# Sparse products of a graph network: three resident groups spread evenly among the streamed slices, two parts of chunks handed on one by one, sums by nodes on two halves of TensorE

## The chip, the cores and the metric

One core of a Trainium2 chip runs the kernel. The metric is the device time of one execution in microseconds (us). Three runs of the kernel before took 1620.92, 1623.40 and 1623.53 us; the median is 1623.4 us.

## What is computed

The reference is four graph layers over 3125 nodes with 64 features and 103125 edges, each followed by a residual sum and a layer norm. What matters here is that everything behind the first layer is a product of one fixed sparse matrix, 3125 by 3125, with a node table `x`:

```
def spmm(x): return segment_sum(x[src] * edge_weight[:, None], dst, num_segments=n)
x = _layernorm(x + L0(x))                        # gather and sum over typed edges
x = _layernorm(x + [agg(x)/deg, x] @ W.T + b)    # agg: the same sum with counts for weights
x = _layernorm(x + spmm(x))
u1 = spmm(x); u2 = spmm(u1); u3 = spmm(u2); u4 = spmm(u3)
feats = [u2, |u1-u2|, |u3-u2|, |u2-u4|, |u4-u3|, ...]
x = _layernorm(x + prelu(feats @ fc_w.T + bias))
```

So there is one product with the matrix of counts and then five with the matrix of weights, each of which needs the result of the one before it.

## The kernel before, in words

The nodes are held as 25 chunks (`CH`) of 125 (`PC`) nodes, a chunk's nodes on the partitions and its 64 features along the free dimension. While the first layer runs (gathers on GpSimd, one-hot matmuls on TensorE, up to about 1105 us of the span), TensorE also builds the two dense matrices, and they are stored in DRAM (`weights_t`, `counts_t`). A matrix is cut by target nodes into 9 groups (`GROUPS`) of three blocks of 125 columns, the last of one block, and by source chunks into 5 slices (`CG`) of 5 chunks each. A full slice is 937.5 KB, a slice of the last group 312.5 KB. In SBUF there is a ring of five slices, filled and emptied slice by slice, and room for three groups that stay (`RES`).

**A product** (TensorE's loop over `k`, L1483 to L1493, with `column_group`, L1445 to L1455) goes through the groups in `ORDER`: 3, 0, 4, 1, 5, 2, 6, 7, 8. Groups 0, 1 and 2 are resident, the others come through the ring. Each chunk of a slice is one float32 matmul (L1454), recorded as two instructions: the chunk of `x` is stationary (128 rows, 64 columns), 375 columns of the slice move, and even chunks sum to the lower 64 PSUM partitions, odd chunks to the upper 64. When a group is through, ScalarE copies its sums into `y_t` (L730), where features lie on the partitions, the even chunks' sum below and the odd chunks' sum above. `by_nodes` (L1460 to L1466) then turns the sums back: for each of the 25 chunks a matmul (L1465) with 128 columns of `y_t` stationary and two identity matrices on top of each other moving, 64 columns. It does chunks 0 to 15 (`FIRST`) ahead of group 8 and the nine others after it. VectorE copies the node sums from PSUM into `cur` (L1187, L1189), ScalarE copies `cur` to a place of its own (L767), and the next product begins when all of `cur` is there (`x_ready`). Behind the counts product and behind the first weights product there is a norm in place of the copy (L1164 to L1173 and `norm`, L1091 to L1105), with each VectorE step over all 25 chunks (1600 elements), the square and the root on ScalarE.

**Loads.** SyncE issues them (`load`, `keep`, `load_product`, L513 to L545). A ring slot is loaded again when TensorE has used it. The three resident groups are loaded during the first product, group by group ahead of the streamed group that comes next: R0, S3, R1, S4, R2, S5, S6, S7, S8.

**The end.** After the fifth product VectorE makes the four differences and their absolute values (L1177, L1180, two at a time), TensorE transposes them in 14 turns of up to four chunks (L1515) and multiplies (L1521, `fc_t` moving), ScalarE copies between the two (L774), VectorE adds the bias (L1200), applies the prelu (L1203, L1204), adds `x` (L1205) and does the last norm, and SyncE stores the result in two transfers (L549).

```
for p, g in enumerate(ORDER):
    if g == GROUPS - 1:
        by_nodes(k, ident2[:, :], 0, FIRST)
    if p in STREAMED: column_group(gg, p, cur, ring, ...)
    else:             column_group(gg, p, cur, resident[:, CG * g:CG * g + CG, :], GB, ...)
by_nodes(k, ident2[:, :], FIRST, CH).then_inc(node_put, 1)
```

## Time and profile before

| what | value |
|---|---|
| median of 3 runs | 1623.4 us (1620.92 to 1623.53) |
| the profiled execution's own time | 1624.14 us |
| its span | 1622.4 us |
| first layer and matrices | up to about 1105 us |
| counts product, norms ahead of the first weights product | to 1150.4 us |
| five weights products with what lies between them | 1150.4 to 1568.0 us |
| differences, last matmuls, norm, store | 1568.0 to 1622.4 us |

The times of the trace are microseconds from the start of the span. A row of the timeline gives the start, the length, the engine and line, the operation and its tiles, how many instructions it merges, and in brackets how long the engine had been idle before it and what ended that. PEld is TensorE's loading of stationary operands, SPq the issue of transfers by SyncE.

### The profile page before, as it was taken

How to read it: one execution, taken by the hardware profiler on the slowest of the kernel's cores; microseconds unless marked ns; L12 is line 12 of the kernel's file. 1: busy time of each engine (PE TensorE's matmuls, PEld its weight loads, DVE VectorE, ACT ScalarE, POOL GpSimd, SP SyncE). 2: the span in 40 equal slices, each digit the busy share in tenths (PEclk: the TensorE clock that was granted, in tenths of full speed). 3: DMA queues.
4: the chain of work that ended last, by engine and by line, in shares of the span. 5: the costliest groups of instructions: out<-in, count | busy, mean ns of one | idle time of the engine just before them, and what ended most of it. 6: DMA issues, size and time to landing. Idle time of an engine off the chain costs nothing.

```text
span 1622.4 us, 27166 instructions
## 1 busy us (share of the span) xinstructions
PE 1267.0 (78%) x7594; PEld 914.9 (56%) x7595; DVE 856.9 (53%) x3124; ACT 786.7 (48%) x1595; POOL 800.0 (49%) x842
## 2 busy tenths in 40 slices
PE   6587776777777777777677774998697999999994
PEld 3376665666666666666566663555344555555564
DVE  4787778878687787868687772222202000000033
ACT  4487777878687787878687871000001000000001
POOL 2477777777777777777777777760000000000000
PEclk9799999999899998989898895899798999999996
...
GB/s 284 132 68 127 121 97 116 105 118 122 106 132 115 119 106 106 124 112 115 115 136 102 114 106 200 326 395 322 420 372 276 296 324 307 328 304 326 305 158 20
...
## 3 DMA queue, kind: packets, MB, share of 16 engines
...
## 4 chain that ended last, share of the span: by engine, by line
PE 39%; POOL 18%; DMA 14%; issue 10%; DVE 9%; ACT 4%; SPq 2%; DVEq 1%; ACTq 1%; POOLq 0%
POOL body L604 18%; PE ps L1454 18%; PE ps L1330 7%; DMA body<-rel_rows,body 7%; DMA body<-weights_t 5%; PE ps L1421 5%; PE ps L1340 3%; ACT body L699 2%; DVE body L957 2%; PE ps L1465 2%; DVE body L953 2%; SPq L487 2%; DVE body L965 1%; PE ps L1521 1%; PE ps L1228 1%
## 5 line engine op out<-in xcount | busy, mean ns | idle before, releaser
L604 POOL DMA_INDIRECT body<-rel_rows,body x806 | 787.8, 977 | 245.9 <-issue 239.8
L1330 PE MATMUL ps<-body 128*128 128x175 f32 (+5 forms) x2418 | 493.3, 359 | 188.3 <-ACT body L699 170.9
L1330 PEld LDWEIGHTS ps<-body 128*128 128x128 f32 (+1 forms) x2418 | 382.6, 174 | 267.1 <-issue 215.7
L699 ACT ACTIVATE body<-body 128x175 f32<-128x175 bf16 (+3 forms) x808 | 327.6, 477 | 143.0 <-DVE body L957 134.1
L1454 PE MATMUL ps<-body 128*64 128x375 f32 (+1 forms) x2250 | 365.3, 463 | 33.9 <-DVE body L1105 23.5
L1454 PEld LDWEIGHTS ps<-body 128*64 128x64 f32 x2250 | 180.4, 136 | 215.3 <-issue 143.4
L1340 PE MATMUL ps<-body 128*128 128x65 f32 x1612 | 224.7, 286 | 58.2 <-DMA body<-rel_rows,body 54.9
L1340 PEld LDWEIGHTS ps<-body 128*128 128x128 f32 x1612 | 212.6, 205 | 84.5 <-issue 70.9
L957 DVE TENSOR_SCALAR body<-body 128x175 bf16<-128x175 f32 (+3 forms) x808 | 238.3, 355 | 0.7 <-issue 0.5
L692 ACT COPY body<-ps 128x950 f32 x203 | 197.4, 972 | 65.1 <-DVE body L933 64.7
L965 DVE TENSOR_SCALAR body<-body 128x128 f32<-128x128 f32 x806 | 180.1, 300 | 82.5 <-PE ps L1340 80.7
L730 ACT COPY y_t<-ps 128x375 f32<-128x375 f32 (+1 forms) x45 | 20.2, 449 | 368.9 <-PE ps L1454 368.9
L953 DVE TENSOR_SCALAR body<-body 128x128 f32<-128x128 f32 x808 | 181.2, 302 | 25.3 <-issue 21.9
L1187 DVE COPY body<-ps 128x1024 f32<-128x1024 f32 x4 | 4.9, 1224 | 310.3 <-PE ps L1454 310.3
L932 DVE TENSOR_TENSOR body<-body,ps 128x50 f32 x203 | 49.9, 246 | 156.6 <-PE ps L1330 152.0
L933 DVE COPY body<-ps 128x475 f32 x203 | 131.8, 649 | 0.1
L703 ACT CAST body<-body 128x512 bf16<-128x512 f32 x202 | 121.8, 603 | 0.0
L693 ACT COPY body<-ps 128x475 f32 x203 | 113.8, 561 | 0.0
L1421 PE MATMUL ps<-body 128*64 128x375 f32 (+1 forms) x450 | 84.9, 485 | 0.2 <-issue 0.2
L1421 PEld LDWEIGHTS ps<-body 128*64 128x64 f32 x450 | 35.0, 141 | 36.0 <-issue 29.9
L757 ACT COPY y_t<-ps 128x375 f32<-128x375 f32 (+1 forms) x9 | 4.0, 449 | 94.9 <-PE ps L1421 94.9
L1170 DVE TENSOR_TENSOR x<-ps,body 128x1600 f32<-128x1600 f32 x1 | 1.8, 1823 | 84.5 <-PE ps L1465 84.5
...
## 6 DMA issues: line engine op xcount, KB each, us to landing
body<-weights_t SPq DMA_DIRECT2D x140, 937.5 KB, 8.0
weights_t<-body SPq DMA_DIRECT2D x120, 312.5 KB
counts_t<-body SPq DMA_DIRECT2D x120, 312.5 KB
body<-counts_t SPq DMA_DIRECT2D x40, 937.5 KB, 8.9
...
body<-weights_t_last SPq DMA_DIRECT2D x25, 312.5 KB, 5.5
weights_t_last<-body SPq DMA_DIRECT2D x5, 312.5 KB
```

The costliest lines, as they stand in the source:

```text
L604: pool.indirect_dma_start(out=gathered[:, b % 2, G * k + s, 0:F], out_offset=None, in_=y_dram[:, :], in_offset=bass.IndirectOffsetOnAxis(a ...
L692: act.copy(stage[:, :, :, bass.ds(q + 1, FW - 1)], frame)
L699: last = act.activation(key_w[:, b, KO[s]:KO[s] + KW[s]], key_b[:, b, KO[s]:KO[s] + KW[s]], ACT.Copy, scale=e_stage[:, half, s0 + s, 2:3])
L703: act.copy(sel_b[:, b, :, :], sel_f[:, b, :, :]).then_inc(sel_ready, 1)
L933: v.tensor_copy(stage[:, 1, :, bass.ds(q2 + 1, FW - 1)], ps[:, 2 * b + 1, 0:FC].rearrange("p (d c) -> p c d", c=CH)[:, :, 1:FW]).then_inc( ...
L953: last = v.tensor_scalar(sel_f[:, b, s, :], iota_f[:, 0:P], e_stage[:, half, s0 + s, 0:1], None, ALU.is_equal)
L957: last = v.tensor_scalar(key_b[:, b, KO[s]:KO[s] + KW[s]], iota_f[:, CH * SUB[s][0]:CH * SUB[s][1]], e_stage[:, half, s0 + s, 1:2], None, ...
L965: last = v.tensor_scalar(dsel[:, b, s, :], iota_f[:, 0:P], to(s), None, ALU.is_equal)
L1330: last = pe.matmul(ps[:, 2 * b + m, CH * SUB[s][0]:CH * SUB[s][1]], sel[:, b, s, :], key[:, b, KO[s]:KO[s] + KW[s]], start=(s == 0), stop= ...
L1340: last = pe.matmul(ps[:, 6 + half, 0:D1], dsel[:, b, s, :], gathered[:, half, G * k + s, :], start=(k == 0 and s == 0), stop=(last_one and ...
L1421: last = pe.matmul(o, x1[:, c, :], m[:, :, ci, :], start=(c < ends[0] + 2), stop=(c >= ends[1] - 2))
L1454: last = pe.matmul(o, x[:, c, :], m[:, 0:blocks, ci, :], start=(c < 2), stop=(c >= CH - 2))
```

## The change

**Order.** Resident are now groups 4, 5 and 6. `SEQ` lists the 45 slices of a product singly: five streamed and three resident in each run of eight, five times, then the five slices of group 8. Streamed groups sum in banks 0 and 1, resident ones in bank 6. SyncE's `keep` and `load` follow this list (R0, S slices 0 and 1, R1, S 2 to 4, R2, then the rest), with a semaphore for each resident slice.

**Parts.** `PARTS` are chunks 0 to 15 and 16 to 24. `by_nodes` of the first part stands at place 33 of 45, ahead of the last slices of group 7; in the counts product, before the slice of group 7. Each part is handed on with counts of its own (`node_put`, `cur_ready`): copies and norms are made part by part, a product starts on chunks 0 to 14 when the first part is there and asks for the second at its sixth slice. The five results lie at places of their own (`kept`), so ScalarE's copy of `cur` goes. TensorE's loop over `k` is written out.

**Sums by nodes.** A chunk is two matmuls of 64 stationary columns, the first to partitions 0 to 63, the second to 64 to 127.

**The end.** The first two differences are made during product 5 (after place 12), and the transposes of turns 0 to 10 stand in product 5 at places 18, 20, ..., 30, 38, 39, 40 and 42. The last matmuls, the prelu, the norm and the store go by parts or by banks of eight chunks.

```diff
-ORDER = [3, 0, 4, 1, 5, 2, 6, 7, 8]
-BANK = [0, 1] * ((GROUPS - 1) // 2) + [6]
-HALVES = [(0, CH // 2), (CH // 2, CH)]
+S_GROUPS = [0, 1, 2, 3, 7]
+R_GROUPS = [4, 5, 6]
+S_SLICES = [(g, cg) for g in S_GROUPS for cg in range(CG)]
+R_SLICES = [(g, cg) for g in R_GROUPS for cg in range(CG)]
+SEQ = []
+for cycle in range(len(S_GROUPS)):
+    own_s, own_r = S_SLICES[5 * cycle:5 * cycle + 5], R_SLICES[3 * cycle:3 * cycle + 3]
+    SEQ += [own_s[0], own_s[1], own_r[0], own_s[2], own_r[1], own_s[3], own_s[4], own_r[2]]
+SEQ += [(GROUPS - 1, cg) for cg in range(CG)]
+SLICES = GROUPS * CG
+POS = {slice_: i for i, slice_ in enumerate(SEQ)}
+STREAM = [slice_ for slice_ in SEQ if slice_[0] not in R_GROUPS]
+DONE = sorted(range(GROUPS), key=lambda g: POS[g, CG - 1])
+BANK = {g: i % 2 for i, g in enumerate(S_GROUPS + [GROUPS - 1])}
+BANK.update({g: 6 for g in R_GROUPS})
 FIRST = 16
-STREAMED = [p for p, g in enumerate(ORDER) if g >= RES]
-assert sorted(ORDER[:-2]) == list(range(GROUPS - 2)) and FIRST * PC + P - PC <= GB * BLK * (GROUPS - 2)
-assert GROUPS % 2 == 1 and ORDER[-1] == GROUPS - 1
+PARTS = [(0, FIRST), (FIRST, CH)]
...
+FIRST_GROUPS = 6
+FIRST_AT = 33
...
+        TURN_AT = {u: 18 + 2 * u for u in range(7)}
+        TURN_AT.update({7: 38, 8: 39, 9: 40, 10: 42})
+        FC_BANKS = [2, 3, 0, 1]
...
+            def keep(r):
                 for cg in range(CG):
-                    sp.dma_start(resident[:, CG * g + cg, :], weights_t[0][g, cg]).then_inc(resident_landed[g], 16)
-            def load_product(k, resident_too):
-                used = GROUPS * k
-                for n, p in enumerate(STREAMED):
-                    if resident_too and n < RES:
-                        keep(n)
-                    load(weights_t, ORDER[p], used)
-                    used = GROUPS * k + p + 1
+                    sp.dma_start(resident[:, CG * (RES - 1 - r) + cg, :], weights_t[0][R_GROUPS[r], cg]).then_inc(resident_landed[r][cg], 16)
+            def load(k, n):
+                g, cg = STREAM[n]
+                sp.wait_ge(slice_used, SLICES * k + CG + POS[STREAM[n - CG]] + 1 if n >= CG else SLICES * (k - 1) + CG + SLICES - CG + n + 1)
+                if g == GROUPS - 1:
+                    sp.dma_start(ring[:, n % CG, 0:LASTB * SL], weights_t[1][cg]).then_inc(landed[n % CG], 16)
+                else:
+                    sp.dma_start(ring[:, n % CG, :], weights_t[0][g, cg]).then_inc(landed[n % CG], 16)
+            sp.wait_ge(x_ready, 1)
+            keep(0)
+            load(1, 0)
+            load(1, 1)
+            keep(1)
+            for n in range(2, CG):
+                load(1, n)
             sp.wait_ge(own_put, 2)
-            load_product(1, True)
+            keep(2)
+            for n in range(CG, len(STREAM)):
+                load(1, n)
             with sp.Fori(2, KP) as k:
-                load_product(k, False)
-            sp.wait_ge(out_ready, 1)
+                for n in range(len(STREAM)):
+                    load(k, n)
...
+            def group_out(k, g):
+                width = LASTB * BLK if g == GROUPS - 1 else GN
+                act.wait_ge(slice_used, SLICES * k + CG + POS[g, CG - 1] + 1)
+                act.copy(y_t[:, g * GN:g * GN + width], ps[:, BANK[g], 0:width]).then_inc(product_copied, 1)
...
+            norm_part(2, 0, x2)
+            norm_part(2, 1, x2)
+            for g in DONE[:FIRST_GROUPS]:
+                group_out(1, g)
+            norm_part(3, 0, x3)
+            for g in DONE[FIRST_GROUPS:]:
+                group_out(1, g)
+            norm_part(3, 1, x3)
+            with act.Fori(2, KP - 1) as k:
+                for g in DONE:
+                    group_out(k, g)
...
+            def centre(n, i, centred):
+                a, b = PARTS[i]
+                link(v.tensor_reduce(ln_s[:, n, a:b], ln_h[:, a:b, :], axis=AX.X, op=ALU.add))
+                link(v.tensor_scalar(ln_m[:, n, a:b], ln_s[:, n, a:b], 1.0 / F, None, ALU.mult))
+                v.tensor_tensor(centred[:, a:b, :], ln_h[:, a:b, :], over(a, b, ln_m[:, n, :]), ALU.subtract).then_inc(sq_in, 1)
+            def scale(n, i, centred):
+                a, b = PARTS[i]
+                v.wait_ge(sq_out, squares_in(n, i))
+                link(v.tensor_reduce(ln_s[:, n, a:b], ln_h[:, a:b, :], axis=AX.X, op=ALU.add))
+                v.tensor_scalar(ln_v[:, n, a:b], ln_s[:, n, a:b], 1.0 / F, EPS, ALU.mult, ALU.add).then_inc(var_in, 1)
+                v.wait_ge(sd_out, roots_in(n, i))
+                link(v.reciprocal(ln_r[:, n, a:b], ln_d[:, n, a:b]))
+                return v.tensor_tensor(centred[:, a:b, :], centred[:, a:b, :], over(a, b, ln_r[:, n, :]), ALU.mult)
...
+            for i, (a, b) in enumerate(PARTS):
+                v.wait_ge(node_put, i + 1)
+                link(v.tensor_tensor(ln_h[:, a:b, :], node_sums[:, a:b, :], over(a, b, rdeg), ALU.mult))
+                link(v.tensor_tensor(ln_h[:, a:b, :], ln_h[:, a:b, :], cur[:, a:b, :], ALU.add))
+                centre(2, i, x2)
+                if i == 0:
+                    means_add(GROUPS - 2)
+                    means_add(GROUPS - 1)
+                scale(2, i, x2).then_inc(cur_ready, 1)
+            v.wait_ge(cur_ready, 2)
+            for i, (a, b) in enumerate(PARTS):
+                v.wait_ge(node_put, 3 + i)
+                link(v.tensor_tensor(ln_h[:, a:b, :], node_sums[:, a:b, :], x2[:, a:b, :], ALU.add))
+                centre(3, i, x3)
+                scale(3, i, x3).then_inc(cur_ready, 1)
+            for k, u in ((2, u1), (3, u2), (4, u3)):
+                for i, (a, b) in enumerate(PARTS):
+                    v.wait_ge(node_put, 2 * k + 1 + i)
+                    v.tensor_copy(u[:, a:b, :], node_sums[:, a:b, :]).then_inc(cur_ready, 1)
...
+            last_used = SLICES * (KP - 1) + CG
+            v.wait_ge(cur_ready, 10)
+            v.wait_ge(slice_used, last_used + POS[R_GROUPS[0], CG - 1] + 1)
+            pair(0, 0, CH, ((u1, u2), (u3, u2)))
+            v.wait_ge(slice_used, last_used + POS[R_GROUPS[1], CG - 1] + 1)
+            for i, (a, b) in enumerate(PARTS):
+                v.wait_ge(node_put, 11 + i)
+                v.tensor_copy(u4[:, a:b, :], node_sums[:, a:b, :]).then_inc(cur_ready, 1)
+                v.wait_ge(cur_ready, 11 + i)
+                pair(1, a, b, ((u2, u4), (u4, u3)))
+            fc_bias = small[:, F:2 * F].unsqueeze(1)
+            for i, (a, b) in enumerate(PARTS):
+                for c in range(a, b, 8):
+                    n = min(8, CH - c)
+                    v.wait_ge(fc_put, c // 8 + 1)
+                    last = v.tensor_tensor(fc_out[:, c:c + n, :], ps[:, FC_BANKS[c // 8], 0:F * n].rearrange("p (c f) -> p c f", f=F),
+                                           fc_bias.to_broadcast([P, n, F]), ALU.add)
+                link(last)
+                v.tensor_scalar(fc_neg[:, a:b, :], fc_out[:, a:b, :], 0.0, small[:, 2 * F:2 * F + 1], ALU.min, ALU.mult)
+                link(v.scalar_tensor_tensor(out=fc_sum[:, a:b, :], in0=fc_out[:, a:b, :], scalar=0.0, in1=x3[:, a:b, :], op0=ALU.max, op1=ALU.add))
+                link(v.tensor_tensor(ln_h[:, a:b, :], fc_sum[:, a:b, :], fc_neg[:, a:b, :], ALU.add))
+                centre(4, i, result)
+                scale(4, i, result).then_inc(out_ready, 1)
...
-            def by_nodes(k, rhs, a, b):
-                pe.wait_ge(sum_copied, GROUPS * (k + 1) + 2 if b == CH else GROUPS * (k + 1))
+            def by_nodes(rhs, i):
+                a, b = PARTS[i]
                 for c in range(a, b):
-                    last = pe.matmul(ps[:, 2 + c // 8, F * (c % 8):F * (c % 8) + F], y_t[:, c * PC:c * PC + P], rhs, start=True, stop=True)
-                return last
+                    for p in (0, P // 2):
+                        last = pe.matmul(ps[p:p + P // 2, 2 + c // 8, F * (c % 8):F * (c % 8) + F], y_t[:, c * PC + p:c * PC + p + P // 2], rhs, start=True, stop=True)
+                last.then_inc(node_put, 1)
...
+                if p == GROUPS - 2:
                     pe.wait_ge(own_read, 1)
-                    by_nodes(0, wa2_t[:, :], 0, FIRST)
+                    pe.wait_ge(sum_copied, 2 + FIRST_GROUPS)
+                    by_nodes(wa2_t[:, :], 0)
                 slice_sums(n)
-            by_nodes(0, wa2_t[:, :], FIRST, CH).then_inc(node_put, 1)
-            with pe.Fori(1, KP) as k:
-                pe.wait_ge(x_ready, k + 1)
-                for p, g in enumerate(ORDER):
-                    gg = GROUPS * k + p
-                    if g == GROUPS - 1:
-                        by_nodes(k, ident2[:, :], 0, FIRST)
-                    if p in STREAMED:
-                        column_group(gg, p, cur, ring, LASTB if g == GROUPS - 1 else GB, streamed(GROUPS + len(STREAMED) * (k - 1) + STREAMED.index(p)))
+            pe.wait_ge(sum_copied, 2 + GROUPS)
+            by_nodes(wa2_t[:, :], 1)
...
+            def product(k, x, between):
+                pe.wait_ge(cur_ready, 2 * k - 1)
+                for i, (g, cg) in enumerate(SEQ):
+                    if i == POS[S_GROUPS[0], FIRST // CI]:
+                        pe.wait_ge(cur_ready, 2 * k)
+                    if i == FIRST_AT:
+                        pe.wait_ge(product_copied, GROUPS * k + FIRST_GROUPS)
+                        by_nodes(ident2[:, :], 0)
+                    between(i)
+                    if cg == 0:
+                        earlier = POS[before[g], CG - 1] < i
+                        pe.wait_ge(product_copied, (GROUPS * k if earlier else GROUPS * (k - 1)) + DONE.index(before[g]) + 1)
+                    blocks = LASTB if g == GROUPS - 1 else GB
+                    if g in R_GROUPS:
+                        r = R_GROUPS.index(g)
+                        pe.wait_ge(resident_landed[r][cg], 16)
+                        m = resident[:, CG * (RES - 1 - r) + cg, :]
                     else:
-                        column_group(gg, p, cur, resident[:, CG * g:CG * g + CG, :], GB,
-                                     lambda cg: pe.wait_ge(resident_landed[g], 16 * CG) if cg == 0 else None)
-                by_nodes(k, ident2[:, :], FIRST, CH).then_inc(node_put, 1)
+                        n = STREAM.index((g, cg))
+                        pe.wait_ge(landed[n % CG], 16 * (GROUPS + len(STREAM) // CG * (k - 1) + n // CG) + 16)
+                        m = ring[:, n % CG, 0:blocks * SL]
+                    m = m.rearrange("p (b c d) -> p b c d", b=blocks, d=BLK)
+                    for ci in range(CI):
+                        c = cg * CI + ci
+                        o = ps[F * (c % 2):F * (c % 2) + F, BANK[g], 0:blocks * BLK].rearrange("p (b d) -> p b d", d=BLK)
+                        last = pe.matmul(o, x[:, c, :], m[:, :, ci, :], start=(c < 2), stop=(c >= CH - 2))
+                    last.then_inc(slice_used, 1)
+                pe.wait_ge(product_copied, GROUPS * k + GROUPS)
+                by_nodes(ident2[:, :], 1)
...
+            def turns(i):
+                for u, at in TURN_AT.items():
+                    if at == i:
+                        pe.wait_ge(feats_ready, 2 if u < 7 else 4)
+                        turn(u)
+            product(KP - 1, u3, turns)
+            def fc_sums(bank):
+                chunks = range(8 * bank, min(8 * bank + 8, CH))
+                for j in range(3):
+                    for c in chunks:
+                        x = (ft0[:, P * c:P * c + P], y_t[:, c * PC:c * PC + P], ft1[:, P * c:P * c + P])[j]
+                        last = pe.matmul(ps[:, FC_BANKS[bank], F * (c % 8):F * (c % 8) + F], x, fc_t[:, (1, 0, 2)[j], :],
+                                         start=(j == 0 and c % 8 == 0), stop=(j == 2), skip_group_check=True)
+                last.then_inc(fc_put, 1)
+            pe.wait_ge(cur_ready, 11)
+            pe.wait_ge(ft_copied, 11)
+            fc_sums(0)
+            pe.wait_ge(feats_ready, 6)
+            for u in range(11, 14):
+                turn(u)
+            fc_sums(1)
+            pe.wait_ge(ft_copied, 14)
+            fc_sums(2)
+            fc_sums(3)
```

## Rows read from the trace of the kernel before

**Rows 1.** Chain that ended last, from 980 us on, shares by line.

```profile
by line: PE ps L1454 45.4%; DMA body<-weights_t 13.4%; PE ps L1421 12.9%; PE ps L1465 4.9%; PE ps L1340 4.0%; PE ps L1521 2.4%; DMA counts_t_last<-body 1.9%; PE ps L1515 1.4%; PE ps L1408 1.3%; SPq L487 1.2%; issue 1.0%; DVE body L1097 1.0%
```

**Rows 2.** Windows of products 1 and 3: length, busy PE, PEld, DVE, ACT, POOL; clock, DMA, GB/s.

```profile
1150.40:1234.66 84.26, 81.80 (x500) 42.07 (x500) 0.00 (x1) 4.04 (x9) 0.00 (x0) 0.96 0.92 371
1326.70:1407.00 80.30, 78.53 (x500) 41.99 (x500) 1.75 (x2) 5.50 (x10) 0.00 (x0) 0.98 0.81 316
```

**Rows 3.** Timeline of PE, from product 2 to the start of product 5.

```profile
1245.40 61.09 PE L1454 MATMUL ps<-body 128*64 128x375 f32 x360 [10.78 <-DVE body L1105]
...
1326.76 61.25 PE L1454 MATMUL ps<-body 128*64 128x375 f32 x360 [1.06 <-DVE body L1189]
1388.25 2.11 PE L1454 MATMUL ps<-body 128*64 128x375 f32 x10 [0.24 <-DMA body<-weights_t]
...
1397.15 3.79 PE L1465 MATMUL ps<-ident,y_t 128*128 128x64 f32 x32
1400.87 2.99 PE L1454 MATMUL ps<-body 128*64 128x125 f32 x50
1404.21 2.22 PE L1465 MATMUL ps<-ident,y_t 128*128 128x64 f32 x18 [0.35 <-ACT y_t L730]
1407.49 5.46 PE L1454 MATMUL ps<-body 128*64 128x375 f32 x30 [1.06 <-DVE body L1189]
1413.11 2.11 PE L1454 MATMUL ps<-body 128*64 128x375 f32 x10 [0.16 <-DMA body<-weights_t]
1415.40 53.25 PE L1454 MATMUL ps<-body 128*64 128x375 f32 x320 [0.19 <-DMA body<-weights_t]
...
1488.72 3.41 PE L1454 MATMUL ps<-body 128*64 128x375 f32 x20 [1.06 <-DVE body L1189]
```

**Rows 4.** Timeline of ACT, two groups of product 3 following each other.

```profile
1336.90 0.47 ACT L730 COPY y_t<-ps 128x375 f32<-128x375 f32 x1 [8.74 <-PE ps L1454]
1345.11 0.47 ACT L730 COPY y_t<-ps 128x375 f32<-128x375 f32 x1 [7.74 <-PE ps L1454]
```

**Rows 5.** Timeline of SPq: first issues of the weights; issues of product 4.

```profile
1123.31 3.01 SPq L531 DMA_DIRECT2D body<-weights_t  x5
...
1401.75 65.36 SPq L520 DMA_DIRECT2D body<-weights_t  x25
```

**Rows 6.** Timeline of PE in product 1: its first matmuls, and those after its last wait.

```profile
1150.41 35.97 PE L1454 MATMUL ps<-body 128*64 128x375 f32 x200 [12.74 <-DVE body L1105]
...
1196.42 26.71 PE L1454 MATMUL ps<-body 128*64 128x375 f32 x150 [0.17 <-DMA body<-weights_t]
```

**Rows 7.** Timeline of PEld, narrow windows: loads of 64 columns, then of 128.

```profile
1415.40 0.14 PEld L1454 LDWEIGHTS ps<-body 128*64 128x64 f32 x2 [0.85 <-DMA body<-weights_t]
1415.46 0.14 PEld L1454 LDWEIGHTS ps<-body 128*64 128x64 f32 x2
...
1478.93 0.19 PEld L1465 LDWEIGHTS ps<-ident,y_t 128*128 128x128 f32 x1
1479.04 0.19 PEld L1465 LDWEIGHTS ps<-ident,y_t 128*128 128x128 f32 x1
```

**Rows 8.** Timeline of DVE in the counts product: adds behind single slices.

```profile
1121.12 0.55 DVE L1155 TENSOR_TENSOR y_t<-y_t,ps 128x375 f32<-128x375 f32 x1 [2.75 <-PE ps L1421]
1123.02 0.55 DVE L1155 TENSOR_TENSOR y_t<-y_t,ps 128x375 f32<-128x375 f32 x1 [1.35 <-PE ps L1421]
```

**Rows 9.** The chain behind the last product, in order of time: start, length, what.

```profile
1567.98 0.77 DVE body L1189
...
1594.08 0.44 PE ps L1515 x4
1594.52 0.84 PE ps L1521 x8
...
1605.30 1.84 DVE x L1205
```

**Rows 10.** Timeline of SPq, the store of the result.

```profile
1615.81 3.94 SPq L549 DMA_DIRECT2D out<-body  x2
```

198 lines of the change are left out of this document (75 added, 123 removed).

## The prediction

> **What bounds the kernel now.** I read the chain of waits first, from 980 us on, since the change touches nothing earlier: 45% of it is the product matmuls (L1454), 13% transfers of weights slices, 5% the sums by nodes (L1465) [rows 1]. The windows then say that TensorE is busy 78.5 of 80.3 us in a product at nearly the full granted clock, 0.98, while the transfers have air, 316 GB/s against 371 in product 1 [rows 2]. So products 2 to 5 are bound by TensorE and by its waits, product 1 by its loads. The timeline of TensorE gives the pieces: between two products it stands still for 10.8 us where a norm lies (12.7 us ahead of product 1) and for 1.06 us where a copy lies; after 36 slices come four that each wait for their transfer; then 32 + 50 + 18 instructions of sums, group 8 and sums [rows 3, 6]. Two products apart by a copy start 81.0 us apart (1326.76 and 1407.49 are 80.7; 1245.40 to 1488.72 is 243.3 for three) [rows 3].
>
> **Prices.** A group of five slices takes 1345.11 - 1336.90 = 8.21 us [rows 4], 1.642 a slice, 65.7 for the 40 full ones. Group 8 takes 2.9 (1400.87 to 1404.21 less the 0.35 wait), sums by nodes 3.72 + 2.2 = 5.9, the last wait for ScalarE's copy 0.35 [rows 3]. That is 74.9, and 76 with the copy between products; about 4.7 of the 80.7 are therefore waits for transfers. Slices land 1415.40 - 1413.11 = 2.29 us apart when TensorE waits for them [rows 3]. The first of these was the fourth of its product, so the first landed at about 1406.3, 4.5 us after its issue at 1401.75 [rows 5].
>
> **Order of the slices.** In the new order eight slices (13.1 us of TensorE) use five transfers (11.4 us), so inside a product no transfer is late; the cover is 1.7 us per eight slices. The matmuls gain and lose nothing by it: even chunks go to one half of the array and odd ones to the other, and two neighbours on different halves run side by side. A single slice of five chunks pays for six: the counts slices that all begin and end on the same half come 1123.02 - 1121.12 = 1.90 us apart [rows 8]. I counted the neighbours through both lists of 40 slices: 104 such steps in the old and 104 in the new order, at 0.632 us each 65.7 us. At the start of a product something stays: its first slice can only be issued when the first slice of group 8 is used, and lands 0.3 + 4.5 us later, while TensorE needs 2.3 (rest of group 8) + 0.35 + 1.1 (second sums) = 3.8; then the second slice comes 2.28 behind and not 1.64. Waits: 1.0 + 0.6 = 1.6 us.
>
> **Sums by nodes.** Now 32 instructions of 128 stationary columns come 0.11 us apart, as do their weight loads [rows 3, 7]; with 64 columns moving it is the load that sets the pace. The change makes twice as many with 64 columns. Such loads are in the trace: two start together at 1415.40, one for each half, the next two 0.06 later [rows 7]. So 50 instructions of today become 50 pairs at 0.06 = 3.0 us, plus 0.15 for a changed form around them: 3.15 in place of 5.9. The other end is group 8, the closest spacing that the trace holds over a stretch, 2.93 / 50 = 0.059 us for each instruction [rows 3]; if that is a floor of issue, 100 of them cost 5.9 and nothing is gained. I take 3.15, because group 8 has 125 moving columns, which alone explain its pace. Not slower than 5.9, because group 8's halves do run side by side.
>
> The Trainium skill, TensorEngine Tiling (Array Packing), section Instruction Overhead, speaks against the edit: about 60 cycles of overhead for each matmul, and "Don't take tiling factor from a dimension that's already small". By that rule the doubled count eats the halved loads; it is the first rival below.
>
> **Product 1.** It is bound by its loads: the 30th slice landed at 1196.4 and was waited for [rows 6]. The new issue order is R0, two S, R1, three S, R2, S5, from the same first issue [rows 5], because the counts loads stand ahead of it. TensorE can start at about 1140 (first part of the norm) but needs the second R group and the third for nothing yet, and waits for slice S5, the 21st to land: 1196.4 - 9 x 2.28 = 1175.9, after 8 places. Then 32 x 1.642 + 2.9 + 3.15 + 0.35 = 58.9. It has stood still for some 10 us before; product 1 of before began so and took 35.97 us for 20 slices [rows 6], 3.1 over the 32.8 at full pace. I take 2.2 (between 1 and 3.5). End at 1237.0. Product 2 begins at once, where before it began at 1245.4: **gain 8.4**. The ten us that the earlier start seems to win are lost to the loads.
>
> **Products 2 to 4.** 65.7 + 2.9 + 3.15 + 0.35 + 1.6 = 73.7 each in place of 81.1: **gain 22.2**. The norm and the copies are hidden: the norm of the first part (7 steps of 16/25 x 1.83 [rows 9], some 9.5 us with small ones) by seven slices and group 8, 14.4 us; that of the second, 5.6 us, by the five slices ahead of the sixth, 8.2 us. Without that cover each would cost what it exceeds it by, at most 11 us once. ScalarE's squares stand between its copies of groups; the copies are first needed two groups later. ScalarE's own copy (L767) was beside TensorE and is worth 0.
>
> **Product 5** carries 11 turns of transposes: four take 0.44 us [rows 9], about 0.15 for leaving and entering the 64 column form (3.72 less 32 x 0.11 [rows 3]), and a broken pair of halves, on average 0.3. 0.9 each, 0.6 to 1.2. 73.7 + 9.9 = 83.6 in place of 1567.98 - 1488.72 = 79.3: **loss 4.3**. Their VectorE work (7.2 us) starts after place 12 and is through by place 18; the ScalarE copies fit between places.
>
> **The end.** Before: 1622.4 - 1568.0 = 54.4 us [rows 9, 10]. After: TensorE goes on at full clock without a wait, 48 instructions at 0.105 [rows 9], nine transposes 1.3, 48 more: 11.4 us until 16 chunks are summed (the second half of the differences, 3.5 us, lies under the first 5). VectorE and ScalarE for 16 chunks: 0.5 bias, 0.7, 7 steps of 1.2, four small ones 0.9 = 10.5; for nine chunks 7.1; the store 6.6 as before [rows 10]. 35.6, taken as 36: **gain 18.3**.
>
> **Sum.** 8.4 + 22.2 - 4.3 + 18.3 = 44.6 us off the profiled execution's own 1624.14: 1579.5. That execution lies 0.7 above the median of the runs, so **1579 us**. With turns, cold start and tail at their ends, its own range is 1569 to 1590.
>
> **Rivals.** (1) *The halves gain nothing.* Then each product is 2.8 us longer, less the 1.0 us of wait that this hides: 2.8 + 4 x 1.75 = 9.8, so 1589. For it: the spacing of 0.059 is the closest in the trace; against: loads of both halves start together. The Trainium skill's TensorE: Matmul & The Clock Gate, Part 1, gives about 62 ns of sequencer work for each matmul with hardware decode off, which would end here too. (2) *Transfers stay late.* If a slice takes over 13.1 / 5 = 2.63 us, or the ring slots come free too late, the 4.7 us of waits in a product remain in place of 1.6: 5 x 3.1 = 15.5, so 1594. For it: only 1.7 us of cover; against: 2.28 to 2.29 wherever TensorE waits for them. (3) *Slower.* Each change of slice between a resident bank and a streamed one ends the side by side running, and every slice costs the 1.90 us of rows 8: 0.26 x 40 x 5 = 52 more, 1631. It decides from 0.22 us a boundary on. Against: today's boundaries inside a group cost nothing, and which half comes next depends on the chunk and not on the bank. (4) *Nothing moves*, because some wait not seen here (say the second part late at every sixth slice) gives the gain back: 1623.
>
> **Chances.** Forecast 0.65, rival 1 0.18, rival 2 0.12, rival 3 0.03, rival 4 0.02. Over 0.2% is what a measurement of this kernel can tell from no change; faster 0.95, same 0.02, slower 0.03. The range runs from 1 us below the forecast's own, through rival 1, to 2 us above rival 2's price, and leaves out rivals 3 and 4 and the tails: 1568 to 1596.
>
> **What would show it.** In the profile after: products 2 to 4 start 73.7 us apart, with waits for transfers at their first two slices only; the 64 instructions of the first sums in about 2.0 us (3.7 if rival 1 holds); in product 1 two waits of about 10 us, after its third and its eighth slice, and its end near 1237; a slice at 1.64 us on average (1.90 by rival 3); 82 to 87 us for product 5; the last 16 us of VectorE work behind TensorE's last matmul. I am wrong in kind if product 2 waits at its sixth slice, or if waits appear in the middle of products.

## The result and the profile after

The changed kernel runs in **1580.84 us** (median of four runs, 1573.42 to 1582.45) against 1623.45 us for the kernel before on the same chip (1620.92 to 1623.53): a ratio of 0.9732, 95% interval 0.97 to 0.9765. The forecast was 1579.0, in a range of 1568 to 1596.

The timeline of TensorE in the profiled execution after (1582.45 us, span 1580.7), from the counts product to the first turns in product 5, answers to [rows 3, 6]. L1584 is the product, L1536 the sums by nodes, L1597 a turn; in brackets stands the idle time ahead and what ended it.

```profile
1113.50 1.27 PE L1490 MATMUL ps<-ident,body 128*64 128x128 f32 x5 [3.97 <-DVE body L1159]
...
1145.76 7.46 PE L1584 MATMUL ps<-body 128*64 128x375 f32 x30 [3.59 <-DMA body<-weights_t]
1161.63 11.23 PE L1584 MATMUL ps<-body 128*64 128x375 f32 x50 [8.41 <-DMA body<-weights_t]
1179.99 43.10 PE L1584 MATMUL ps<-body 128*64 128x375 f32 x249 [7.14 <-DMA body<-weights_t]
...
1223.25 2.03 PE L1536 MATMUL ps<-ident,y_t 128*64 128x64 f32 x62
1225.05 14.37 PE L1584 MATMUL ps<-body 128*64 128x375 f32 x120
1239.77 1.27 PE L1536 MATMUL ps<-ident,y_t 128*64 128x64 f32 x36 [0.35 <-ACT y_t L772]
1242.76 2.08 PE L1584 MATMUL ps<-body 128*64 128x375 f32 x10 [1.72 <-DMA body<-weights_t]
1245.00 52.35 PE L1584 MATMUL ps<-body 128*64 128x375 f32 x319 [0.15 <-DMA body<-weights_t]
...
1316.35 2.08 PE L1584 MATMUL ps<-body 128*64 128x375 f32 x10 [1.05 <-DMA body<-weights_t]
...
1390.43 2.08 PE L1584 MATMUL ps<-body 128*64 128x375 f32 x10 [0.93 <-DVE body L1259]
...
1464.65 2.08 PE L1584 MATMUL ps<-body 128*64 128x375 f32 x10 [1.22 <-DMA body<-weights_t]
1468.15 28.02 PE L1584 MATMUL ps<-body 128*64 128x375 f32 x170 [1.42 <-DMA body<-weights_t]
```

Three things are to be seen. Products 2 to 5 begin 73.6, 74.1 and 74.2 us apart, 73.96 on average, where before they were 81 apart [rows 3]; their only waits for transfers are at the first two slices, then 319 instructions run in one piece. The first 62 instructions of the first sums take 1223.25 to 1225.05, 1.80 us: 0.029 us each, 0.058 a pair. In product 1 TensorE waits 3.59, 8.41 and 7.14 us for slices, and the rows between are slow: three slices take 7.46 us and five 11.23, where at 1.64 us a slice they would take some 5 and 8.

The windows of product 1 and of product 3 say the same as shares (columns as in [rows 2]). TensorE is 98% busy in product 3; in product 1 it is the transfers that never stop, at 398 GB/s, while the granted clock (third from the end) is 0.85 on average.

```profile
1142.00:1226.00 84.00, 64.87 (x404) 32.05 (x402) 7.08 (x12) 3.81 (x9) 0.00 (x0) 0.85 1.00 398
...
1316.00:1390.00 74.00, 72.64 (x550) 41.87 (x550) 1.78 (x3) 4.04 (x9) 0.00 (x0) 1.00 0.89 345
```

The chain that ended last, in product 5 and behind it, answers to [rows 9] (start, length, what):

```profile
1496.16 0.59 PE ps L1597 x4
1496.75 3.31 PE ps L1584 x20
...
1545.48 1.27 PE ps L1536 x36
1546.75 5.50 PE ps L1613 x48
1552.25 0.99 PE ps L1597 x9
1553.24 5.32 PE ps L1613 x48
...
1558.58 0.70 DVE body L1286
...
1576.30 0.76 DVE body L1228
```

Two slices between turns take 3.31 us, full pace, and a turn 0.59. The last sums end at 1546.75; TensorE feeds the final matmuls without a gap until 1558.56, VectorE and ScalarE are through at 1577.06, and the span ends at 1580.7, 33.95 us behind the sums.

**A yardstick.** The first layer, which the change doesn't touch, ends at different times: the first transposes of the counts product began at 1110.69 in the profiled execution before and at 1113.50 in the one after, and over the thirteen profiled executions of this study between 1106.4 and 1116.5. A price of a few microseconds drowns in that. So each experiment is given by its median and also by its **rest**: the span less the start of those transposes, all of one execution. It takes out the first layer, not the rest of the spread from one execution to the next. The rest was 511.7 before (1622.4 - 1110.7), 467.2 after (1580.7 - 1113.5), and 466.3 in a later profiled execution of the same kernel; their mean, 466.75, is what the variants of the kernel after are compared with. Experiments 1 to 4, 5 to 8 and 9 to 11 ran on a chip each, on which the kernel before took 1624.87, 1628.79 and 1624.29 us.

### The profile page after: what moved, and what is told of

It reads as the page before. It is cut to its first block, busy times and chain, and to the rows that moved or that the text cites. A ratio compares the mean times of both kernels' runs of the same rounds, so it can differ in the third digit from the quotient of the medians.

```text
span 1580.7 us, 27702 instructions
## 1 busy us (share of the span) xinstructions
PE 1237.7 (78%) x7894; PEld 901.9 (57%) x7895; DVE 857.3 (54%) x3149; ACT 782.0 (49%) x1594; POOL 802.4 (51%) x842
## 3 DMA queue, kind: packets, MB, share of 16 engines
q14 instruction: 136, 1.11, 0.2%
## 4 chain that ended last, share of the span: by engine, by line
POOL 35%; PE 34%; issue 12%; DMA 11%; DVE 3%; SPq 2%; ACT 1%; ACTq 1%; DVEq 0%; POOLq 0%
POOL body L646 35%; PE ps L1584 20%; PE ps L1508 5%; DMA body<-rel_rows,body 5%; DMA body<-weights_t 4%; PE ps L1427 3%; PE ps L1417 2%; PE ps L1315 1%; SPq L527 1%; DMA counts_t_last<-body 1%; PE ps L1536 1%; SPq L562 1%; DMA body<-type 1%; PE ps L1613 1%; ACT body L741 1%
## 5 line engine op out<-in xcount | busy, mean ns | idle before, releaser
L1417 PE MATMUL ps<-body 128*128 128x175 f32 (+5 forms) x2418 | 502.3, 363 | 175.6 <-ACT body L741 161.1
L1417 PEld LDWEIGHTS ps<-body 128*128 128x128 f32 (+1 forms) x2418 | 387.8, 176 | 256.8 <-issue 204.8
L1584 PE MATMUL ps<-body 128*64 128x375 f32 (+1 forms) x2250 | 356.8, 463 | 26.1 <-DMA body<-weights_t 25.1
L1584 PEld LDWEIGHTS ps<-body 128*64 128x64 f32 x2250 | 188.6, 136 | 185.8 <-issue 113.0
L1427 PE MATMUL ps<-body 128*128 128x65 f32 x1612 | 221.1, 283 | 71.1 <-DMA body<-rel_rows,body 64.6
L1427 PEld LDWEIGHTS ps<-body 128*128 128x128 f32 x1612 | 209.2, 202 | 97.1 <-issue 69.1
L1014 DVE TENSOR_SCALAR body<-body 128x175 bf16<-128x175 f32 (+3 forms) x808 | 234.3, 351 | 0.2 <-issue 0.2
L1010 DVE TENSOR_SCALAR body<-body 128x128 f32<-128x128 f32 x808 | 183.4, 302 | 23.2 <-issue 19.9
L1259 DVE COPY body<-ps 128x1024 f32<-128x1024 f32 (+1 forms) x6 | 5.9, 991 | 211.7 <-PE ps L1536 211.7
L1508 PE MATMUL ps<-body 128*64 128x375 f32 (+1 forms) x450 | 84.5, 488 | 0.2 <-issue 0.2
L1508 PEld LDWEIGHTS ps<-body 128*64 128x64 f32 x450 | 35.4, 142 | 35.3 <-issue 30.3
```

Of the source, the lines that this page charges most:

```text
L1010: last = v.tensor_scalar(sel_f[:, b, s, :], iota_f[:, 0:P], e_stage[:, half, s0 + s, 0:1], None, ALU.is_equal)
L1014: last = v.tensor_scalar(key_b[:, b, KO[s]:KO[s] + KW[s]], iota_f[:, CH * SUB[s][0]:CH * SUB[s][1]], e_stage[:, half, s0 + s, 1:2], None, ...
L1417: last = pe.matmul(ps[:, 2 * b + m, CH * SUB[s][0]:CH * SUB[s][1]], sel[:, b, s, :], key[:, b, KO[s]:KO[s] + KW[s]], start=(s == 0), stop= ...
L1427: last = pe.matmul(ps[:, 6 + half, 0:D1], dsel[:, b, s, :], gathered[:, half, G * k + s, :], start=(k == 0 and s == 0), stop=(last_one and ...
L1508: last = pe.matmul(o, x1[:, c, :], m[:, :, ci, :], start=(c < ends[0] + 2), stop=(c >= ends[1] - 2))
L1584: last = pe.matmul(o, x[:, c, :], m[:, :, ci, :], start=(c < 2), stop=(c >= CH - 2))
```

## Experiments

Theory A throughout is the prediction's: halves side by side, slices that are never late inside a product. All except the fourth are edits of the kernel after.

### 1. The sums with 128 stationary columns again

```diff
-                    for p in (0, P // 2):
-                        last = pe.matmul(ps[p:p + P // 2, ...], y_t[:, c * PC + p:c * PC + p + P // 2], rhs, ...)
+                    last = pe.matmul(ps[:, ...], y_t[:, c * PC:c * PC + P], rhs, ...)
```

> The changed kernel with the sums by nodes undone: one matmul of 128 stationary columns a chunk, as before. Theory (halves cost 0.058 us a pair and are worth 2.8 us a product, of which the wait at the start of the next product gives back about 1.0): products 2 to 4 start 73.96 + 1.75 = 75.7 us apart, the wait at the first slice is gone or under 0.2 us, the 32 instructions of the first sums take 3.7 us, and the whole is 9 to 11 us slower than the changed kernel, 1590. Rival (the halves gained nothing in the end, since the next product waits for its slices anyway): periods stay within 0.3 us of 73.96.

1588.76 us (1584.07 to 1591.03), ratio 0.9761 (0.974 to 0.9782), 7.9 over the kernel after; rest 474.7, also 7.9 over. The products begin 75.67 us apart. TensorE's timeline at the end of product 2:

```profile
1299.92 3.79 PE L1535 MATMUL ps<-ident,y_t 128*128 128x64 f32 x32
1303.64 14.37 PE L1583 MATMUL ps<-body 128*64 128x375 f32 x120
1318.36 2.22 PE L1535 MATMUL ps<-ident,y_t 128*128 128x64 f32 x18 [0.35 <-ACT y_t L772]
1320.64 4.66 PE L1583 MATMUL ps<-body 128*64 128x375 f32 x24
```

Half as many instructions take twice as long, 3.72 us to the next one. The last row has no wait in front of it: the slower sums hide the start wait, so that a product pays 1.7 us of the 2.8, close to the 1.75 in the first rival's sum. The rival itself is out: the halves do gain. By the ratios to the kernel before, the loss is 4.7 us (0.0029 x 1624) with intervals that overlap, so this rests on the rows and on the 75.67 against 73.96 us.

### 2. The same 64-column matmuls, all lower halves and then all upper ones

```diff
-                for c in range(a, b):
-                    for p in (0, P // 2):
+                for p in (0, P // 2):
+                    for c in range(a, b):
```

> The changed kernel with the same 64 column matmuls in another order: all lower halves of a part, then all upper ones, so that neighbours are on the same half of the array. Theory A (the gain comes from running side by side): no pairs, so each instruction costs its own load, about 0.058 us and 100 of them 5.8 us: no better than whole sums, periods near 75.7 us. Theory B (the gain comes from the smaller load alone, two loads of one half following each other as fast as two on both): 64 instructions of the first sums still 2.0 us, periods 73.96.

1589.49 us (1587.71 to 1594.34), ratio 0.9785 (0.9763 to 0.9807); rest 475.5, 8.7 over the kernel after; the products begin 76.30 us apart. TensorE's timeline of the first sums:

```profile
1294.83 3.65 PE L1536 MATMUL ps<-ident,y_t 128*64 128x64 f32 x63
1298.27 0.53 PE L1584 MATMUL ps<-body 128*64 128x375 f32 x1
```

The same instructions in the same number now come 0.055 us apart (3.44 us for 63) and not 0.029. The whole gain of the edit is in the order: it needs neighbours on different halves of the array. 0.055 is half of the 0.11 of 128 columns [rows 7], which fits a load that sets the pace on one half; cutting it in two alone wins nothing.

### 3. Whole groups in a row, in place of the cycle of five and three

```diff
-    SEQ += [own_s[0], own_s[1], own_r[0], own_s[2], own_r[1], own_s[3], own_s[4], own_r[2]]
...
+SEQ = [(g, cg) for g in (0, 4, 1, 5, 2, 3, 6, 7, GROUPS - 1) for cg in range(CG)]
```

> The changed kernel with the slices in order of whole groups (0, 4, 1, 5, 2, 3, 6, 7, 8; three resident still, parts, halves and turns as in the change). Theory (spreading the resident slices removed the waits for transfers): the five streamed slices at a product's start come 2.28 us apart while TensorE takes 1.64, waits of 1.0 + 4 x 0.64 = 3.6 us, and group 3 right behind group 2 waits some 3 us more; periods 73.96 - 1.6 + 6.6 = 79 us, 20 to 25 us slower in all than the changed kernel. Rival (the waits went because of the parts, which let TensorE run through, and the order matters little): periods within 1.5 us of 73.96.

1600.42 us (1598.5 to 1602.83), ratio 0.9844 (0.9825 to 0.9863), 19.6 over the kernel after; rest 485.9, 19.1 over. The products begin 79.67 us apart. TensorE's timeline of product 3:

```profile
1322.67 2.11 PE L1581 MATMUL ps<-body 128*64 128x375 f32 x10 [0.24 <-DMA body<-weights_t]
...
1328.65 41.04 PE L1581 MATMUL ps<-body 128*64 128x375 f32 x240 [1.60 <-DMA body<-weights_t]
1369.84 2.11 PE L1581 MATMUL ps<-body 128*64 128x375 f32 x10 [0.15 <-DMA body<-weights_t]
...
1397.72 0.85 PE L1581 MATMUL ps<-body 128*64 128x125 f32 x10 [0.78 <-DMA body<-weights_t_last]
```

As many bytes are loaded as in the kernel before and in the kernel after (25 full slices and five small ones a product), only the order differs from the latter. With each group in one block the waits are back: at the start, behind two streamed groups in a row, and at group 8. In brackets stand 0.15 to 0.24 us, but the slices begin 2.3 us apart where they cost 1.64: a slice that runs alone takes 2.11 us in its row, where in a run it takes 1.64, so a small bracket stands for a wait of 0.6 us. Mixed among the streamed slices the resident ones are worth 5.7 us more in a product than in blocks (79.67 - 73.96).

### 4. The kernel before with the halves only

```diff
-                    last = pe.matmul(ps[:, ...], y_t[:, c * PC:c * PC + P], rhs, ...)
+                    for p in (0, P // 2):
+                        last = pe.matmul(ps[p:p + P // 2, ...], y_t[:, c * PC + p:c * PC + p + P // 2], rhs, ...)
```

> The kernel before with one edit alone: the sums by nodes as two matmuls of 64 stationary columns. Theory: 2.8 us less TensorE work a product, but the next product's first slices wait for their transfers and the last group's slices do as well; the 1.7 us saved ahead of group 8 is kept, the 1.1 us behind it partly lost, so products 2 to 5 start 78.5 to 79.5 us apart in place of 80.7 and the whole is 9 to 14 us faster than before, 1610 to 1614. Rival (transfers bound it already): periods stay at 80.5 and the whole gains under 4 us.

1616.69 us (1608.58 to 1621.43) against 1624.87, ratio 0.9952 (0.9927 to 0.9978), 8.2 less; rest 499.4, 12.3 less than before. The products begin 78.48 us apart, 2.6 less than before. TensorE's timeline into product 4:

```profile
1321.43 2.02 PE L1466 MATMUL ps<-ident,y_t 128*64 128x64 f32 x62
...
1407.29 2.11 PE L1454 MATMUL ps<-body 128*64 128x375 f32 x10 [1.38 <-DMA body<-weights_t]
1409.62 2.11 PE L1454 MATMUL ps<-body 128*64 128x375 f32 x10 [0.22 <-DMA body<-weights_t]
```

The sums run at the same pace as after. A little of their gain goes to slices that are now waited for at the start of product 4 (1.38 us, where the copy of 1.06 ended the idle time before [rows 3]).

### 5. Loads of product 1 in the order of use

```diff
-            keep(0)
-            load(1, 0)
-            load(1, 1)
-            keep(1)
...
+            for i, (g, cg) in enumerate(SEQ):
+                if g not in R_GROUPS:
...
+                    load(1, n)
+                elif at < len(kept_slices):
+                    keep_slice(*kept_slices[at])
+                    at += 1
```

The first load is now a streamed slice, which needs a slot of the ring; in the kernel after it is a resident slice, which needs none.

> The changed kernel with product 1's loads issued slice by slice in the order of use, resident slices two or three places ahead, in place of whole resident groups. Theory (the two long waits of product 1 are the order of its loads and nothing else): 40 slices at 2.28 us are then its bound, no single wait over 2 us, the sums of product 1 end some 10 us earlier against the first counts matmul behind the norm (1241.04 - 1113.50 = 127.5 us in the changed kernel, 117 to 119 here), later products as before, 8 to 10 us faster in all. Rival (the start of product 1 is bound elsewhere, by the issue of SyncE or by the ring's slots): under 3 us.

1574.93 us (1570.61 to 1578.84), ratio 0.9676 (0.9637 to 0.9715), 5.8 less than the kernel after run beside it (experiment 8). The sums of product 1 ended 122.2 us behind the counts product's transposes, against 127.4 in the kernel after (127.5 and 127.3): a gain of 5.2 where I had expected 8 to 10. The rest is 463.4, only 3.4 less. The windows show where the difference went (columns as above):

```profile
1130.00:1135.00 5.00, 4.56 (x83) 3.40 (x81) 3.30 (x4) 0.00 (x0) 0.00 (x0) 1.00 0.90 320
1135.00:1160.00 25.00, 18.23 (x124) 9.79 (x125) 10.84 (x18) 2.64 (x5) 0.00 (x0) 0.86 1.01 421
```

From 1135 on the transfers run without air, at 421 GB/s, and TensorE now waits at most 2.17 us at a time for the next slice. The last slice that is waited for is the 36th of the loads and begins at 1214.23, 87.8 us behind the first issue (1126.46); 4.5 us for the first and 2.28 for each of the 35 others, as in the prediction, would be 84.3. So with this order product 1 is bound by the rate of its loads, and order only decides how much of TensorE's work is left behind the last one. A part of the missing gain is the edit's own: the first issue comes 14.8 us behind the transposes, in the kernel after 13.3, since SyncE first waits for TensorE to free a slot. The 5 us at 320 GB/s are lost in the same way, in front of later slots. In this profiled execution products 2 to 5 began 74.7 us apart, 0.55 more than in the two of the kernel after on average, and over three products that is the 1.7 us between its gain of 5.2 and the 3.4 of its rest.

### 6. Two resident slices behind group 8

```diff
-SEQ += [(GROUPS - 1, cg) for cg in range(CG)]
+SEQ = [s for s in SEQ if s not in R_SLICES[-2:]] + [(GROUPS - 1, cg) for cg in range(CG)] + R_SLICES[-2:]
...
```

What SyncE's `load` waits for follows the new places of the slices.

> The changed kernel with the last two resident slices moved behind group 8, so that the ring's slots come free 3.3 us earlier against the next product. Theory (what is left of waits in products 2 to 4 is the first two slices of each, since they can only be issued when group 8 is used): these waits vanish, the last copy is 0.2 us longer, periods 72.3 to 72.8 in place of 73.96, 5 to 6 us faster in all. Rival (the transfers then run late in the middle, because seven streamed slices stand nearly in a row): periods within 0.4 us of 73.96, with waits elsewhere.

1576.30 us (1573.29 to 1580.34), ratio 0.9691 (0.9653 to 0.973), 4.4 less than experiment 8; rest 463.8, 3.0 less. The products begin 73.58 us apart; I had expected 72.3 to 72.8. TensorE's timeline at the end of product 2:

```profile
1307.07 4.01 PE L1589 MATMUL ps<-body 128*64 128x125 f32 x30 [0.95 <-DMA body<-weights_t_last]
1311.64 1.27 PE L1541 MATMUL ps<-ident,y_t 128*64 128x64 f32 x36 [0.56 <-ACT y_t L777]
1312.74 7.49 PE L1589 MATMUL ps<-body 128*64 128x375 f32 x46
```

The waits at the start are gone (the last row has none), and two new ones stand in their place: 0.95 us for a slice of group 8, which now comes earlier than its load, and 0.2 more for ScalarE's copy, which now takes a whole group of 375 columns at the end. A wait was moved, not removed.

### 7. Both together

Experiments 5 and 6 in one kernel.

> Both edits, loads in order of use and two resident slices last. If the two causes are separate places, their gains add: 13 to 16 us faster than the changed kernel, 1565 to 1568. If product 1's later end hides one of them, under 11.

1571.66 us (1567.34 to 1575.29), ratio 0.9652 (0.9615 to 0.969), 9.05 less than experiment 8; rest 457.0, 9.8 less. Added, the two gains by the medians give 10.2, as if they touched different waits; by the rests they give 6.4, so a single execution settles it to some 3 us only. I had expected 13 to 16, the sum of two over-estimates.

### 8. The kernel after, again beside experiments 5 to 7

> The changed kernel once more beside these, to compare on one chip: 1576 to 1583, periods of products 2 to 4 of 73.7 to 74.3 us, end of product 1's sums 127 to 128.5 us behind the first counts matmul.

1580.71 us (1572.22 to 1587.68), ratio 0.971 (0.9664 to 0.9757): the first median again, within 0.2 us. The products begin 74.36 us apart, 0.4 more than in the first profiled execution. In both the second slice of a product begins 2.2 to 2.4 us behind the first in most products, and 3.5 to 3.7 in one.

### 9. Product waits for both parts of the norm at once

```diff
-                pe.wait_ge(cur_ready, 2 * k - 1)
+                pe.wait_ge(cur_ready, 2 * k)
```

> The changed kernel with the handoff in two parts undone on TensorE's side: a product starts when both parts are there. Theory (the parts hide 5.6 us of the norm ahead of product 2 and 1.1 us of copy ahead of products 3 to 5, less the 1.7 us of waits for slices that stand there anyway): the first matmul of product 2 comes 5.5 to 6 us behind the end of product 1's sums in place of 1.7, products 3 to 5 start at most 0.3 us later against the product before, 3 to 5 us slower in all than the changed kernel, 1584 to 1586. Rival (parts are what removed the 10.8 us between products, and without them most comes back): product 2 over 8 us behind, and over 8 us slower in all.

1582.0 us (1579.54 to 1584.83), ratio 0.9738 (0.9709 to 0.9767). I had expected 1584 to 1586. Its median is 1.3 over that of experiment 8, on another chip; by the ratios it is 4.5 slower (0.0028 x 1624), and by the rest (471.9) 5.2. TensorE's timeline at both ends of product 2:

```profile
1236.78 1.27 PE L1536 MATMUL ps<-ident,y_t 128*64 128x64 f32 x36 [0.35 <-ACT y_t L772]
1243.68 55.55 PE L1584 MATMUL ps<-body 128*64 128x375 f32 x329 [5.63 <-DVE body L1228]
...
1318.05 2.08 PE L1584 MATMUL ps<-body 128*64 128x375 f32 x10 [0.89 <-DVE body L1259]
```

The norm behind product 1 costs 5.63 us in place of 1.1 to 1.7, once, and the copies behind the later products cost nothing, since the wait for the first slice covers them. So of the 10.8 us between products 1 and 2 of before, the norm made in two parts removes 5.2, and the wait for only the first of the two parts another 3.9 to 4.5; what is left is the wait for the first slice. Ahead of product 1 the wait grew as well, from 3.59 to 7.74 us, and cost nothing: its sums ended 127.0 us behind the transposes (127.5 and 127.3 in the kernel after), as the loads bind there. The intervals of the two ratios overlap, so this rests on the rows: 5.63 us against 1.72 and 1.11.

### 10. The eleven turns behind product 5

```diff
-        TURN_AT = {u: 18 + 2 * u for u in range(7)}
-        TURN_AT.update({7: 38, 8: 39, 9: 40, 10: 42})
+        TURN_AT = {}
...
+            for u in range(11):
+                turn(u)
             pe.wait_ge(ft_copied, 11)
```

> The changed kernel with turns 0 to 10 of the transposes taken out of product 5 and put in a row behind it, ahead of the last matmuls. Theory (a turn costs product 5 about 0.62 us, as its rows show, while in a row each one waits for ScalarE's copy of the one before, some 1.2 us): product 5 7 us shorter, 75 to 76 us, the end behind it 12 to 14 us longer, 5 to 7 us slower in all than the changed kernel. Rival (it is the same work, moved): within 2 us of the changed kernel.

1592.42 us (1590.95 to 1600.04), ratio 0.9823 (0.979 to 0.9855): 11.7 over the median of experiment 8, 18 by the ratios; rest 482.8, 16.1 over. I had expected 5 to 7. Product 5 got shorter, 74.8 us from sums to sums in place of 83.3. TensorE's timeline behind it:

```profile
1534.68 0.66 PE L1596 MATMUL ps<-ident,body 128*128 128x128 f32 x4 [0.68 <-ACT body L822]
...
1546.69 1.12 PE L1596 MATMUL ps<-ident,body 128*128 128x128 f32 x4 [0.68 <-ACT body L822]
1548.48 3.68 PE L1612 MATMUL ps<-fc_t,body 128*128 128x64 f32 x16 [0.68 <-ACT body L822]
```

And its windows (TensorE's busy time first, the granted clock third from the end):

```profile
1532.00:1538.70 6.70, 3.31 (x25) 2.12 (x21) 3.52 (x5) 2.94 (x5) 0.00 (x0) 0.99 0.01 2
1538.70:1548.40 9.70, 6.04 (x21) 3.74 (x21) 0.00 (x0) 3.18 (x6) 0.00 (x0) 0.50 0.00 0
1548.40:1558.90 10.50, 10.42 (x49) 10.42 (x50) 0.00 (x0) 0.03 (x1) 0.00 (x0) 0.50 0.00 0
```

In a row each turn waits 0.68 us for ScalarE's copy of the one ahead. TensorE is busy for 3.31 of 6.70 us, then the granted clock falls from 0.99 to 0.50, which is 1.2 GHz in place of 2.4. From there four transposes take 1.12 in place of 0.66 us, and the first 48 matmuls of the end, which have nothing to do with the turns, 10.5 us where they took 5.5. The turns cost 16.4 us and the clock 6.8 behind them (1532.08 to 1567.04 is 35.0 us; 1546.75 to 1558.56 were 11.8): 23.2 us more against 8.6 saved, and the remaining 1.5 of the rest are start waits (74.7 us from product to product against 74.2). What I had left out was the clock. It is also a part of what the turns inside product 5 bought: a TensorE that stays busy, and stays at 2.4 GHz until the last sums for the first 16 chunks (1.00 granted from 1546.7 to 1558.6). The kernel before lost it in the same place. There TensorE stood idle for 2.42 us ahead of the turns at 1575.94, with 1.00 granted, and then ran at 0.50 to 0.53 up to 1593. The chain that ended last, a turn and its eight matmuls, which at full clock take 0.44 and 0.84 us [rows 9]:

```profile
1579.43 0.85 PE ps L1515 x4
1580.29 1.60 PE ps L1521 x8
```

From 1575.94 to 1593.09 that is 17.15 us where the same work at full clock would take 9.0 (17.15 x 1.28 / 2.45). So of the 20.5 us that the change wins at the end some 8 are the clock, an estimate from these rows.

### 11. Both edits of product 1 and of the start, mended

One resident slice inside group 8 and one behind it; in product 1 the slot of the ring is asked for after the resident loads that need none.

```diff
...
+SEQ = [s for s in SEQ if s not in R_SLICES[-2:]] + _s8[:2] + R_SLICES[-2:-1] + _s8[2:] + R_SLICES[-1:]
...
+            for step in ("S0", "S1", "R0", "R1", "R2", "R3", "S2", "S3", "S4", "R4", "R5"):
...
```

> The version with both later edits, mended in two places: one of the two held back resident slices stands inside group 8 (the wait of 0.9 us for group 8's last slices should go), and four resident slices are issued ahead of the third streamed one in product 1, so that SyncE's wait for a ring slot leaves no gap in the transfers. Theory: periods of products 2 to 4 of 72.4 to 72.8 us (73.4 with both edits as they were), sums of product 1 end 119.5 to 121 us behind the first counts matmul (122.5), 3 to 6 us faster than both edits, 1566 to 1569. Rival (the transfers bound these products altogether, 25.6 MB each): periods stay at 73.4.

**1565.71 us** (1559.78 to 1570.82), ratio 0.9641 (0.9614 to 0.9668): the fastest of all, 15.0 under the median of experiment 8, 11.2 under by the ratios; rest 455.0, 11.7 under. TensorE's timeline, end of product 1 and starts of products 3 to 5:

```profile
1211.32 1.76 PE L1594 MATMUL ps<-body 128*64 128x375 f32 x9 [1.27 <-DMA body<-weights_t]
...
1230.12 1.27 PE L1546 MATMUL ps<-ident,y_t 128*64 128x64 f32 x36 [0.56 <-ACT y_t L782]
...
1303.50 54.45 PE L1594 MATMUL ps<-body 128*64 128x375 f32 x329
...
1376.21 54.56 PE L1594 MATMUL ps<-body 128*64 128x375 f32 x329
```

Products begin 72.6 us apart (1231.21 to 1448.95 is 217.7 for three) with no wait for a transfer in them, inside the 72.4 to 72.8 expected. Product 1 missed its number again: its sums ended 122.7 us behind the first transposes, where 119.5 to 121 were expected. It still waits for slices until 1211.3, and experiment 5, whose order of loads was not mended, stood at 122.2: the mended order won nothing. Its last wait is for the 36th of the loads too, 88.2 us behind the first issue (1123.11 to 1211.32), in experiment 5 87.8, which points to the rate of the loads as the floor. Here too two streamed slices stand ahead of all resident ones, and the first issue comes 14.4 us behind the transposes; an order that begins with resident slices and then follows the use was not run.

## Why the prediction was right, and where its terms were off

The mechanism held. That the sum of the terms came out to 0.1 us is luck: its terms missed by 1.2 and 1.3 us one way and by 0.3 and 2.2 the other. Measured from the counts product's transposes in both executions, so that the 2.8 us of the first layer drop out:

| term | predicted | measured | worked out from |
|---|---|---|---|
| product 1 | +8.4 | +7.2 | its sums end at 1241.04 - 2.81 = 1238.2, not 1237.0 |
| products 2 to 4 | +22.2 | +20.9 | 1463.43 - 1241.04 = 222.4 for three, against 3 x 81.1 |
| product 5 | -4.3 | -4.0 | 1546.75 - 1463.43 = 83.3, against 79.3 |
| the end | +18.3 | +20.5 | 1580.7 - 1546.75 = 33.95, against 54.4 |
| sum | 44.6 | 44.6 | rest 511.7 - 467.2 = 44.5 |

- **Order of the slices: right.** 319 instructions run without a wait for a transfer, and waits stand at the first two slices only. Second rival (late transfers): out. Experiment 3 shows that the order does it: the bytes are the same in both, and the parts and the halves as well. The third rival (1.90 us a slice at a change of bank) would have added 10.4 us to each product; none is there.
- **Sums by nodes: right.** 1.80 us for 62 instructions, near 2.0 for all 64; experiment 1 has 75.67 against 73.96 per product, experiment 2 shows side by side as the cause. The Trainium skill, TensorEngine Tiling (Array Packing), section Instruction Overhead, gives about 60 cycles a matmul; at 2.4 GHz that is an estimate of 0.025 us, and the 0.029 measured stands just above it. So its price agrees with the trace. Its warning is against a factor taken from a dimension that is already small, and the prediction misread it as a case against this edit: what is cut here are the 128 stationary columns, whose load took 0.11 us, and the 64 moving columns stay whole. The Trainium skill, TensorE: Matmul & The Clock Gate, Part 1, gives about 62 ns of sequencer work for each matmul with hardware decode off. These matmuls begin 0.029 us apart, so it is not what binds them; which way of decoding was on, no run here shows.
- **Start of a product: a little under.** 1.6 us were taken. Counted as the wait for the first slice and what the second begins later than 1.64 us behind it, 2.3, 1.6, 1.6 and 3.1 were seen in products 2 to 5, in the later execution 1.7, 1.6, 3.2 and 2.0.
- **Product 1: mechanism right, sizes off.** Two waits stand where they were put, after the third and the eighth slice. They are 8.4 and 7.1 us and not 10 each, because TensorE ran the slices ahead of them slowly: the granted clock was 0.50 from 1145 to 1150 and from 1160 to 1165. At full clock the rows of 7.46 and 11.23 us would be some 5.4 and 8.7 long (1.64 a slice and the 0.47 that a row shows more at its end), and the waits 10.5 and 9.7; this is an estimate from these rows. The slow slices cost nothing, as they lie ahead of a wait for the loads. That TensorE began at 1145.76 and not at 1142.8 (1140 and the 2.8 us of the first layer), waiting for its first slice, cost nothing for the same reason. What decides is slice S5: it landed just ahead of 1179.99, where 1175.9 + 2.8 = 1178.7 had been worked out. That is the 1.2 us of the table. Behind it the cold start was sized well: 1241.04 - 1179.99 = 61.05 us against 58.9 at full pace, 2.15 where 2.2 was taken. After the idle 7.14 us the clock stood at 0.56 for 5 us, then at 1.00:

```profile
1180.00:1185.00 5.00, 5.00 (x18) 2.35 (x20) 0.00 (x0) 0.00 (x0) 0.00 (x0) 0.56 1.01 422
```

- **A turn: over-priced, inside its bounds.** 0.9 us was taken; a turn itself takes 0.59. Without its start waits product 5 takes 83.3 - 3.1 = 80.2 us from sums to sums, product 4 73.9 - 1.6 = 72.3, so eleven turns cost 7.9 us, 0.72 each. Of the 2.0 us too many 1.5 were made up by start waits of 3.1 in place of 1.6.
- **The end: over-priced by 2 us.** TensorE's 11.8 us and VectorE's 18.5 were worked out as 11.4 and 17.6 (10.5 + 7.1), with 0.5 for rounding. The store took 3.6 us (1577.06 to 1580.7) where 6.6 was carried over from before: it is now cut in two parts, and the one of the first 16 chunks goes out ahead of the last norm. The last term of the sum was a copy of an old row for a step that the change had cut up. One sign missed with it: VectorE's work ends 12.5 us behind TensorE's last matmul (1564.58 to 1577.06) and not 16. Some 8 us of what the end won are TensorE's clock (experiment 10); they were in the sum without being named, since it priced the new end by rows at full clock and took it from the old total.

Of the expectations of the experiments, these failed in size. By far: experiment 5 (8 to 10, measured 5.8 by the medians and 5.2 at product 1's end), experiment 7 (13 to 16, measured 9.05), experiment 10 (5 to 7, measured 11.7 to 18, clock left out), product 1 in experiment 11 (119.5 to 121, measured 122.7). By less: experiment 1 (9 to 11 slower, measured 7.9), experiment 2 (near 75.7 a product, measured 76.30), experiment 3 (20 to 25, measured 19.6), experiment 4 (9 to 14 faster, measured 8.2), experiment 6 (72.3 to 72.8 a product, measured 73.58, a wait that took the place of the old one), experiment 9 (1584 to 1586, measured 1582.0, though by the ratios the loss of 4.5 lies in the 3 to 5 expected).

What stays open: why the first layer ends up to 10 us apart from execution to execution, and why the second slice of a product comes 2.2 us behind the first in one product and 3.5 in another.
